# A graph network's edge stages cut to 1563 columns, and the decoder's pieces moved within the table stage

## The edit

The number of edge columns for the scatters, the edge description and the gathers falls from 1568 to 1563 (200000 / 128, rounded up), so that the last slab has 11 columns instead of 16. The sort and the histogram keep 1568 columns, and the histogram reads the keys through a third load in that layout. The running maximum gives each partition 1563 consecutive sorted edges, and its last slab lands, is read and is stored in three parts instead of four. In the table stage the decoder's pieces for windows A and B, issued before and after tiles 0 to 12, are issued after tiles 2 to 30, and the turning of y for window A-1 moves from ahead of tile 0 to behind tile 2. At the head of steps 3 and 4 the transposes of the last window's new state come after 20 tiles of the first product instead of 12.

```diff
@@ -35,7 +35,10 @@
 BANKS = -(-COLS // BANK)
 BLOCK_WORDS = SLAB + SLAB // 2
 SLAB_EDGE_BITS = 11
-PER = COLS
+
+PER = -(-EDGES // P)
+LAST_SLAB_EDGES = PER - (SLABS - 1) * SLAB
+SCATTERED = [16 * SLAB * (SLABS // 2), 16 * (SLAB * (SLABS // 2 - 1) + LAST_SLAB_EDGES)]
 
 
...
@@ -124,13 +127,13 @@
         if s >= first + 2:
 
             pool.wait_ge(landed[slot], 16 * SLAB * (s // 2))
-        for j in range(SLAB):
+        for j in range(SLAB if s < SLABS - 1 else LAST_SLAB_EDGES):
             nc.gpsimd.indirect_dma_start(
                 out=dram["counts"],
                 out_offset=bass.IndirectOffsetOnAxis(ap=indices[:, s, j:j + 1], axis=0),
                 in_=counts[:, s, j:j + 1], in_offset=None).then_inc(landed[slot], 16)
     for slot in range(2):
-        pool.wait_ge(landed[slot], 16 * SLAB * ((first + count) // 2))
+        pool.wait_ge(landed[slot], min(16 * SLAB * ((first + count) // 2), SCATTERED[slot]))
 
 
...
@@ -742,11 +750,12 @@
             done(v.tensor_tensor(mem["run_in_end"][:], run_in[:], no_run[:], ALU.add))
 
             done(v.tensor_scalar(table_index[:], key, (1 << DST_SHIFT) - 1, None, ALU.bitwise_and))
-            done(v.tensor_scalar(prev, key, DST_SHIFT, P - 1, ALU.logical_shift_right, ALU.bitwise_and))
-            done(v.tensor_scalar(xor, key, DST_SHIFT + 7, HIGH - 1, ALU.logical_shift_right, ALU.bitwise_and))
-            settled()
-            done(v.tensor_copy(low[:], prev))
-            done(v.tensor_copy(high[:], xor))
+            dve.wait_ge(counted_in, 16)
+            done(v.tensor_scalar(wide_a, counted, DST_SHIFT, P - 1, ALU.logical_shift_right, ALU.bitwise_and))
+            done(v.tensor_scalar(wide_b, counted, DST_SHIFT + 7, HIGH - 1, ALU.logical_shift_right, ALU.bitwise_and))
+            settled()
+            done(v.tensor_copy(low[:], wide_a))
+            done(v.tensor_copy(high[:], wide_b))
             settled()
             assert key_step.value == KEY_STEPS
@@ -810,6 +819,8 @@
                 done(v.tensor_scalar(needed, needed, 1, None, ALU.logical_shift_right), windows_step)
                 settled(windows_step)
                 done(v.tensor_scalar(needed, needed, float(16 * SLAB), -1.0, ALU.mult, ALU.add), windows_step)
+                settled(windows_step)
+                done(v.tensor_scalar(needed, needed, float(SCATTERED[slot] - 1), None, ALU.min), windows_step)
             settled(windows_step)
 
         @block.tensor
@@ -1216,12 +1227,13 @@
                 if t:
                     gates(t - 1, FULL_WINDOWS, LAST)
                 if t < STEPS:
-                    half(t, 0, WIN, 0, last_tile=12)
+                    cut = 12 if t == WAVES else 20
+                    half(t, 0, WIN, 0, last_tile=cut)
                     if t == WAVES:
                         next_m(1, FULL_WINDOWS - 1, WIN)
                     else:
                         next_m(t - 1, FULL_WINDOWS, LAST)
-                    half(t, 0, WIN, 0, first_tile=12)
+                    half(t, 0, WIN, 0, first_tile=cut)
                     if t == WAVES:
                         next_m(1, FULL_WINDOWS, LAST)
                     half(t, 0, WIN, 1)
@@ -1325,11 +1337,11 @@
             steps_of(pe, first, body)
 
             A, B = WINDOWS - 2, WINDOWS - 1
-            turn_y(A - 1)
             for k in range(TILES):
                 table_tile(k)
-                for at_, piece, m in ((1, decode_hidden, A), (2, decode, A), (3, turn_back, A), (6, turn_y, A),
-                                      (7, decode_hidden, B), (8, decode, B), (9, turn_back, B), (12, turn_y, B)):
+                for at_, piece, m in ((2, turn_y, A - 1), (5, decode_hidden, A), (7, decode, A), (10, turn_back, A),
+                                      (16, turn_y, A), (19, decode_hidden, B), (21, decode, B), (24, turn_back, B),
+                                      (30, turn_y, B)):
                     if k == at_:
                         piece(m)
 
@@ -1625,7 +1637,7 @@
             A, B = WINDOWS - 2, WINDOWS - 1
             for k in range(TILES):
                 bias_tile(k)
-                for at_, piece, m in ((3, residual, A), (5, normalise, A), (9, residual, B), (11, normalise, B)):
+                for at_, piece, m in ((11, residual, A), (13, normalise, A), (25, residual, B), (27, normalise, B)):
                     if k == at_:
                         piece(m)
 
...
@@ -1690,7 +1703,7 @@
                 slot = s % 2
                 if s >= 2:
                     pool.wait_ge(slot_read[slot], s // 2)
-                for j in range(SLAB):
+                for j in range(SLAB if s < LAST_SLAB else LAST_SLAB_EDGES):
                     edge = s * SLAB + j
                     landed = last_gathered[j // QUARTER] if s == LAST_SLAB else gathered[slot]
                     nc.gpsimd.indirect_dma_start(
...
@@ -1724,22 +1737,23 @@
                                 self_bias[:].unsqueeze(1).broadcast_to([P, T, FEAT]), ALU.add).then_inc(self_biased, 1)
 
             def maxima(pair, slot, again, final=False):
-                first = pair * (2 * SLAB) + slot * SLAB
-                v.tensor_copy(cap_slots[:, slot, :], mem["cap"][:, bass.ds(first, SLAB)]).then_inc(masks, 1)
+                first, edges = pair * (2 * SLAB) + slot * SLAB, LAST_SLAB_EDGES if final else SLAB
+                v.tensor_copy(cap_slots[:, slot, :edges], mem["cap"][:, bass.ds(first, edges)]).then_inc(masks, 1)
                 dve.wait_ge(masks, pair * 2 + (slot + 1))
                 if not final:
                     dve.wait_ge(gathered[slot], pair * (16 * SLAB) + 16 * SLAB)
                 if again:
                     dve.wait_ge(written[slot], pair * 16)
-                for j in range(SLAB):
+                for j in range(edges):
                     if final and j % QUARTER == 0:
-                        dve.wait_ge(last_gathered[j // QUARTER], 16 * QUARTER)
+                        a, b = last_parts[j // QUARTER]
+                        dve.wait_ge(last_gathered[j // QUARTER], 16 * (b - a))
                     before = best[:, slot, j - 1, :] if j else best[:, 1 - slot, SLAB - 1, :]
                     if again or slot or j:
                         dve.wait_ge(step, first + j)
                     v.scalar_tensor_tensor(out=best[:, slot, j, :], in0=before, scalar=cap_slots[:, slot, j:j + 1],
                                            in1=rows[:, slot, j, :], op0=ALU.min, op1=ALU.max).then_inc(step, 1)
-                dve.wait_ge(step, first + SLAB)
+                dve.wait_ge(step, first + edges)
                 if not final:
                     dve.sem_inc(slot_read[slot], 1)
 
...
```

More of the change, by code:

```diff
@@ L56 @@
 LOWEST = -3.4028234663852886e38
-assert SORTED >= EDGES and SLABS % 2 == 0
+assert SORTED >= EDGES and SLABS % 2 == 0 and 8 < LAST_SLAB_EDGES <= SLAB
 assert 1 << SLAB_EDGE_BITS == SLAB * P and PAD_NODE >> 9 == WINDOWS and PAD_NODE >> 7 < 64
@@ L644, in sem @@
             return ctx.enter_context(nc.semaphore(name))
-        prev, key, xor = (sb(name, [P, PER], I32)[:] for name in ("key_before", "key", "key_changes"))
+        wide_a, key, wide_b = (sb(name, [P, COLS], I32)[:] for name in ("key_before", "key", "key_changes"))
+        prev, key, xor = wide_a[:, :PER], key[:, :PER], wide_b[:, :PER]
+        counted = sb("counted_keys", [P, COLS], I32)[:]
+        counted_in = sem("counted_keys_in")
         same, ones_row = sb("same_dst", [P, PER], F32)[:], sb("ones_row", [P, PER], F32)
@@ L651, in describe_edges @@
         kept = sem("edge_rows_kept")
-        low, high = sb("dst_low", [P, PER], BF16), sb("dst_high", [P, PER], BF16)
+        low, high = sb("dst_low", [P, COLS], BF16), sb("dst_high", [P, COLS], BF16)
         iota_f = sb("iota_row", [P, P], F32)
@@ L698, in _ @@
                 sp.dma_start(to, dram["keys"][n:n + P * PER].rearrange("(p c) -> p c", p=P)).then_inc(keys_in, 16)
+            sp.dma_start(counted, dram["keys"][1:1 + SORTED].rearrange("(p c) -> p c", p=P)).then_inc(counted_in, 16)
             sp.wait_ge(key_step.sem, KEY_STEPS)
@@ L1664, in running_maximum @@
         gathered = [sem("gathered_0"), sem("gathered_1")]
-        last_gathered = [sem(f"last_slab_gathered_{q}") for q in range(4)]
+        last_parts = [(a, min(a + QUARTER, LAST_SLAB_EDGES)) for a in range(0, LAST_SLAB_EDGES, QUARTER)]
+        last_gathered = [sem(f"last_slab_gathered_{q}") for q in range(len(last_parts))]
         consts = sem("max_constants")
@@ L1702, in _ @@
             pool.wait_ge(written[1], 16 * (SLABS // 2 - 1))
-            pool.wait_ge(last_written, 64)
+            pool.wait_ge(last_written, 16 * len(last_parts))
             for k in range(TILES):
@@ L1806, in _ @@
             pe.wait_ge(step, PER)
-            nc.tensor.transpose(psum[:, 1, 0:P], best[:, 1, SLAB - 1, :], ident[:]).then_inc(join_turned, 1)
+            nc.tensor.transpose(psum[:, 1, 0:P], best[:, 1, LAST_SLAB_EDGES - 1, :], ident[:]).then_inc(join_turned, 1)
             pe.wait_ge(join_step, 5)
```

(9 more changed lines are left out.)

## The program it belongs to

```python
# N = 6250 nodes, 128 features, E = 200000 edges sorted by dst, 8 relations
h = relu(layernorm(x))
h = relu(h @ enc_w1.T + enc_b1) @ enc_w2.T + enc_b2
for w in conv_w:                                  # 5 steps
    agg = segment_sum((h @ w)[src], dst)
    h = gru(agg, h)                               # gates r, z, candidate n
x = x + sigmoid(relu(relu(h) @ dec_w1.T + dec_b1) @ dec_w2.T + dec_b2)

y = relu(layernorm(x))
hw = einsum('ni,rio->rno', y, weight)             # 8 relations and a self part
agg = segment_max(hw[rel, src] + bias[rel], dst)  # 0 where a node has no edge
x = x + relu(hw[-1] + agg + bias[-1])
```

## Where the time went without the edit

| | before |
|---|---|
| time, median of 3 runs | 5799.85 us |
| the profiled execution: its time, its span | 5790.16 us, 5788.4 us |
| GpSimd busy | 3062.6 us (53%) |
| TensorE matmul busy | 2207.2 us (38%) |
| VectorE busy | 1808.6 us (31%) |
| scatters into the count matrix (L128) | 1568, 1511.4 us busy |
| gathers of the edge rows (L1696) | 1568, 1493.1 us busy |

### One profiled run, no edit

One profiled execution on the slowest core, in us unless ns is written; L12 is line 12 of the kernel. 1 busy time (PEld: TensorE's weight loads), 2 busy tenths in 40 slices (PEclk: granted clock), 3 DMA queues, 4 the chain that ended last, 5 costly groups with the idle time before them and its releaser, 6 DMA issues. The chain is left out here.

```text
span 5788.4 us, 32097 instructions
## 1 busy us (share of the span) xinstructions
PE 2207.2 (38%) x10044; PEld 1141.3 (20%) x10044; DVE 1808.6 (31%) x3806; ACT 389.6 (7%) x643; POOL 3062.6 (53%) x3201
## 2 busy tenths in 40 slices
PE   1215522320334456799999999810000000000001
PEld 1114511110112222344444444410000000000001
DVE  9979930100000101141111122632223222232224
ACT  1100003100000000031111122100000000000000
POOL 0007777777777777500000000177777777777776
PEclk8555556665667778899999999955555555555555
DMA  9410001111212233447777766533333333333333
GB/s 412 196 45 11 0 1 35 32 45 39 60 57 59 85 115 107 126 122 253 234 226 243 230 223 203 215 104 109 103 103 103 106 108 103 103 103 107 106 103 96
DMA packets 517902, 699.14 MB, mean 121 GB/s; under 512 B 107717, under 2 KB 455878, under 8 KB 505110
## 3 DMA queue, kind: packets, MB, share of 16 engines
q1 hardware_dynamic: 415862, 591.03, 29.8%
q0 software_dynamic: 101920, 106.58, 7.0%
HBM read 477.37 MB, written 220.01 MB: 120 GB/s over the span
## 5 line engine op out<-in xcount | busy, mean ns | idle before, releaser
L1696 POOL DMA_INDIRECT gathered<-scratch_table,late_parts x1568 | 1493.1, 952 | 1791.0 <-ACTq L1641 1313.4
L128 POOL DMA_INDIRECT scratch_counts<-cells x1568 | 1511.4, 964 | 484.0 <-issue 477.7
L1740 DVE SCALAR_TENSOR_TENSOR best<-best,cap_slots,gathered 128x128 f32<-128x128 f32 x1568 | 554.9, 354 | 1325.1 <-DMA gathered<-scratch_table,late_parts 1260.6
L1805 PE MATMUL banks<-identity,all_through_spread 128*128 128x128 f32 x1 | 0.4, 446 | 1866.6 <-DVE all_through_spread L1758 1866.6
L1524 DVE SCALAR_TENSOR_TENSOR difference<-banks,packed,gate_r 128x512 f32<-128x512 f32 (+1 forms) x65 | 46.8, 720 | 1676.9 <-ACT gate_z L1381 1676.7
L1250 PE MATMUL banks<-counts_window,m_parts 128*128 128x512 f16 (+1 forms) x1274 | 289.5, 394 | 702.0 <-DMA counts_window<-scratch_counts 701.1
L1143 PE MATMUL banks<-counts_window,m_parts 128*128 128x512 f16 (+1 forms) x2548 | 532.9, 367 | 4.1 <-DMA counts_window<-scratch_counts 3.2
L1805 PEld LDWEIGHTS banks<-identity,all_through_spread 128*128 128x128 f32 x1 | 0.2, 183 | 1866.6 <-issue 1866.6
L1250 PE MATMUL banks<-counts_window,late_parts 128*128 128x512 f16 (+1 forms) x1274 | 291.6, 390 | 85.1 <-DMA counts_window<-scratch_counts 65.6
L1143 PEld LDWEIGHTS banks<-counts_window,m_parts 128*128 128x128 f16 x2548 | 242.1, 98 | 291.7 <-issue 26.6
L1250 PEld LDWEIGHTS banks<-counts_window,m_parts 128*128 128x128 f16 x1274 | 127.3, 104 | 864.5 <-issue 726.6
(11 more groups left out here) (250 smaller groups left out, 2243.3 us busy)
## 6 DMA issues: line engine op xcount, KB each, us to landing
counts_window<-scratch_counts SPq DMA_DIRECT2D x48, 3200.0 KB, 11.8
counts_window<-scratch_counts SPq DMA_DIRECT2D x48, 3072.0 KB, 11.9
scratch_maxima<-best SPq DMA_DIRECT2D x97, 1024.0 KB, 4.0
scratch_counts<-zeros SPq DMA_DIRECT2D x13, 6272.0 KB, 51.2
counts_window<-scratch_counts SPq DMA_DIRECT2D x55, 512.0 KB, 6.2
scratch_counts<-cells POOLq DMA_INDIRECT x1568
scratch_table<-counts_window SPq DMA_DIRECT2D x49, 512.0 KB, 2.6
gathered<-scratch_table,late_parts POOLq DMA_INDIRECT x1568, 2.5
```

The costliest lines, as they stand in the source:

```text
L128: nc.gpsimd.indirect_dma_start(out=dram["counts"], out_offset=bass.IndirectOffsetOnAxis(ap=indices[:, s, j:j + 1], axis=0), in_=counts[:, ...
L1696: nc.gpsimd.indirect_dma_start(out=rows[:, slot, j, :], out_offset=None, in_=dram["table"], in_offset=bass.IndirectOffsetOnAxis(ap=mem["ta ...
L1740: v.scalar_tensor_tensor(out=best[:, slot, j, :], in0=before, scalar=cap_slots[:, slot, j:j + 1], in1=rows[:, slot, j, :], op0=ALU.min, op ...
```

## Timing with the edit

The edit hardly moved the run time (-0.35%).

The changed kernel took 5778.82 us (median of 6 runs, 5777.45 to 5779.48), the kernel before in the same series 5800.08 us (5796.76 to 5802.31). The ratio is 0.9965 with a 95% interval of 0.9954 to 0.9975: 21.3 us less, by the interval 14.5 to 26.7 us.

A forecast was written before the change was run, and what follows sets the result against it. The prediction took GpSimd's gathers to pace the last stage and TensorE's step 0 to be what waits for the scatters. It summed 6.3 + 9 + 2.5 = 17.8 us, 5799.85 to about 5782 us, 8 times in 10 between 5777 and 5790.

The forecast's parts named there:

- The window's wait: Step 0, window 11: TensorE's 12.82 us wait before the second half, laid to slow padding packets; 9 us taken as gain.
- The gathers: Last stage: paced by GpSimd's gathers, 1.257 us apart; five fewer remove 6.3 us from the path.
- The table stage: Table stage: head wait of 2.58 us goes, tile 1 still waits, bias-add waiting stays in some form; gain 2.5 us.
- The step heads: Heads of steps 3 and 4: transposes show no wait, so moving them to tile 20 gives nothing.
- The way to a slower kernel: Table stage: nine spread pieces each stall TensorE 2.58 us, 23 us against the gathers' 6.3, about 5817 us; slower: 0.03.

## Review

### Why the kernel became faster, and where the prediction was right or wrong

**The main cause** is not that work was saved on GpSimd but that slow writes disappeared. In the kernel before, the last five scatters write only padding, into neighbouring 2-byte cells. Their packets took about 450 ns each, against 12 ns for those of ordinary edges, and beside them the load of the counts for the second half of step 0's window 11 took about 235 ns a packet, against about 50 ns with the padding's cells spread (both over 2420 to 2430 us): TensorE stood idle for 12.82 us before that half. With these five scatters left out and nothing else changed, the kernel took 12.6 us less (5779.1 us against 5791.74), and with all 1568 scatters kept but the neighbouring spare cells 256 bytes apart, 12.9 us less (5778.88 us). The second run shows that the five scatters themselves cost nothing on the path that these times can tell; what cost was that their cells were neighbours.

The page "DMA: Bandwidth & Descriptors" of the Trainium skill, section Specifications, says that transfers under 512 B are done as a read-modify-write. Every scatter here writes 2 bytes at a place, and most were quick, so the size alone was not the price. With the cells 256 bytes apart two of them still lie within 512 bytes, and the packets took 12 ns, so two writes within 512 bytes were not the price either. Why neighbouring cells are slow stays open: no run here looks inside a write.

**The window's wait** was forecast to go, for this reason, but by 9 us of the 12.8, since the one column that is half padding was expected to keep its share. This term was sized too small: the wait fell to 0.90 us, and the stretch from the window's first matmul to its gates by 13.3 us, of which 1.4 us came from the 48 matmuls behind the wait. They took 11.95 us after 12.8 us of idling and 10.53 us after 0.9 us. In the three traces where the half-filled column is the only padding left, 0.9, 1.2 and 4.7 us of waiting remain, and the load's packets took about 63, 74 and 81 ns (2420 to 2430 us); with spread cells there is no wait, at 50 ns. So that column may still cost a little; no run leaves it out alone.

**The gathers** were forecast at five times 1.257 us, 6.3 us. Between the kernel with only the scatters cut and the one that also has 1563 gathers lie 6.5 us, and in their traces the gathers span 1969.8 and 1963.6 us, 6.2 us less. This is the plain part: a stage that one engine paces loses one pace for each instruction.

**The table stage** was forecast at 2.5 us, because a wait of 2.58 us at its head, for the turning of y, would vanish; that tile 1 waits for the last cell's candidate was named, but nothing was taken off for it. The stretch from the last turning back to the last table matmul did become 1.6 us shorter (97.80 to 96.2 us; the old order gave 97.77 to 98.53 in the other traces), but that step of the argument failed. The head wait went and tile 1's wait took 1.78 us in its place, with 0.66 and 1.12 us for the bias adds: 3.56 us in all, against 2.58, 0.69 and 0.39, or 3.66 us, before. The waits that went and came have one origin. The normalisation of y stands ahead of the last cell's gates on ScalarE in both orders, and with it two table loads of 1.28 us each, 3635.07 to 3637.98 us in the kernel before and 3627.60 to 3630.51 us in the changed one, whose ScalarE rows are:

```profile
3627.60 1.28 ACT L1430 ACT_TABLE_LOAD   x1 [2.58 <-DVE late_parts L1572]
3628.90 0.30 ACT L1430 ACTIVATE late_parts<-late_parts,second_eps 128x4 f32<-128x4 f32 x1
3629.21 1.28 ACT L1392 ACT_TABLE_LOAD   x1
3630.51 0.37 ACT L1392 ACTIVATE gate_r<-banks,gate_bias 128x128 f32<-128x128 f32 x1
```

What became shorter is TensorE's busy time on the same instructions, by its granted clock. Here is the view by stretches of the kernel before and then of the changed one, over this part; behind the stretch come its us, each engine's busy time, TensorE's granted clock, the DMA share and GB/s:

```profile
3631.90:3636.00 4.10, 3.61 (x16) 3.32 (x16) 1.94 (x9) 1.12 (x2) 0.00 (x0) 0.58 0.00 0
...
3638.10:3644.00 5.90, 5.90 (x13) 2.79 (x14) 2.89 (x8) 1.70 (x5) 0.00 (x0) 0.71 0.00 0
...
sum 97.80, PE 94.12 PEld 40.63 DVE 70.35 ACT 12.31 POOL 0.00; mean PE 23.53 PEld 10.16 DVE 17.59 ACT 3.08 POOL 0.00
```

```profile
3624.80:3627.40 2.60, 2.58 (x16) 2.58 (x17) 1.81 (x9) 0.23 (x1) 0.00 (x0) 0.70 0.00 0
3627.40:3632.00 4.60, 2.82 (x7) 0.98 (x5) 2.05 (x9) 3.62 (x6) 0.00 (x0) 0.80 0.00 0
3632.00:3637.00 5.00, 4.34 (x13) 2.06 (x14) 3.68 (x8) 0.58 (x2) 0.00 (x0) 1.00 0.34 140
...
sum 96.20, PE 92.59 PEld 40.32 DVE 70.12 ACT 12.45 POOL 0.00; mean PE 23.15 PEld 10.08 DVE 17.53 ACT 3.11 POOL 0.00
```

Before, TensorE had idled 2.58 us and began the tiles at a mean granted clock of 0.71 (1.00 is the 2.4 GHz level, 0.50 the 1.2 GHz one). In the new order tile 0 still ran partly at the low level, but from tile 1 on the clock was 1.00: 94.12 against 92.59 us busy, 1.5 of the 1.6 us. Of these, however, 1.0 us lies ahead of tile 0, in the last cell's matmuls (3.61 against 2.58 us busy, at 0.58 and 0.70), which stand ahead of all that the change moves in this stage. In the repeat of the kernel before these matmuls were as quick (2.50 us), the head wait was then 3.29 us and the stretch 98.53 us. So a size near the forecast is in part luck, and how much the move itself gives stays open. With the pieces and the transposes put back the ratio to the kernel before was 0.9967, with them moved 0.9965, so the measured times do not resolve the table stage's part.

**The step heads** were forecast to give nothing, since the transposes had no wait there. That held: from the previous window's transposes to the gates of window 0, the changed kernel's two heads took 40.37 and 37.63 us, and five traces with the old place 38.53 to 40.91 and 35.95 to 39.80 us. The old place's heads differ among themselves by up to 3.85 us, and their length goes with the granted clock (40.91 us at a mean of 0.89, 35.95 us at 1.00), so a small effect of the move could not be seen.

**The way to a slower kernel** that was named, nine spread pieces that each stall TensorE by 2.58 us, did not come about: of the nine only window A's residual, which delays a bias add, shows a wait, 1.12 us. The measured 5778.82 us lies below the forecast 5782 us and inside the range, 5777 to 5790 us. The parts nearly add up: 12.6 for the scatters, 6.5 for the gathers and 1.6 for the table stage make 20.7 of the 21.3 us, though the first two come from another series than the whole, and the last rests on one trace of the new order. The forecast sum of 17.8 us fell short mainly by the window's wait, 9 us for 12.6.

### What to carry to other kernels

When a load takes longer than its like, look at the time per packet of the queue beside it, not at how many instructions that queue has left: 450 ns against 12 pointed to the cause before any run. Padding that is harmless in its result can still be costly by where it is written, and spreading its addresses gave the same gain here as leaving it out, as far as these times can tell. A wait that is taken off one engine's queue is a gain only if the next condition of the same instruction, and of the one behind it, was already met; ask which one comes second, and what it waits for in turn.

### What was not expected of the hardware

Scattered 2-byte writes took about 12 ns a packet when their cells lay apart and about 450 ns when 128 of them lay side by side, and beside the slow ones TensorE waited 11 to 13 us for a large load on the other queue, whose packets took 216 to 235 ns instead of about 50. Half such a column cost far less than in proportion in the changed kernel's trace (the last 128 packets took 12 ns each). GpSimd's pace for indirect transfers was 1.2570 to 1.2574 us in five traces and 1.2601 us in the sixth, about 0.25% apart; with the scatters' like difference that is 8.9 us over 3136 transfers, some two fifths of the change's whole gain. Two single profiles (11.0 us apart) show about half of what the runs showed (21.3 us).
